# A first batch whose k stack is issued by ScalarE, with one clear and some loads moved

**Profile.** One profiled execution on the slowest core, in us unless ns is written; L12 is line 12 of the kernel. 1 busy time (PEld: TensorE's weight loads), 2 busy tenths in 40 slices (PEclk: granted clock), 3 DMA queues, 4 the chain that ended last, 5 costly groups with the idle time before them and its releaser, 6 DMA issues.

```text
span 475.2 us, 7382 instructions
## 1 busy us (share of the span) xinstructions
PE 366.9 (77%) x2368; PEld 133.2 (28%) x2368; DVE 299.3 (63%) x902; ACT 308.8 (65%) x389; POOL 196.6 (41%) x190
## 2 busy tenths in 40 slices
PE   3379899899899899899999999520126896888750
PEld 2213223223233233232233222100015553443330
DVE  4836758859859859859769554679986562441010
ACT  1179998999999999999998999325603342323220
POOL 5724215325324334334235102010007688888754
PEclk9969999999999999999999999855555999888895
DMA  4563303223233233133123200131002355554422
GB/s 113 152 232 83 98 1 100 61 80 89 60 88 82 57 102 80 50 108 83 46 81 87 70 25 1 46 98 59 1 0 78 106 116 104 106 96 75 87 22 22
DMA packets 41023, 36.16 MB, mean 76 GB/s; under 512 B 4460, under 2 KB 38540, under 8 KB 40724
## 3 DMA queue, kind: packets, MB, share of 16 engines
q1 hardware_dynamic: 34836, 29.20, 21.5%
q0 software_dynamic: 6144, 6.43, 8.2%
HBM read 14.33 MB, written 8.54 MB: 48 GB/s over the span
## 4 chain that ended last, share of the span: by engine, by line
PE 39%; DVE 20%; ACT 11%; POOL 11%; issue 10%; DMA 4%; SPq 2%; POOLq 1%; DVEq 0%; ACTq 0%
PE pv_ps L1446 15%; PE s_ps L1432 10%; ACT probs L469 10%; POOL out L715 7%; DVE qk_aug L1165 4%; POOL qk_aug L701 3%; PE m_ps L1456 2%; DVE k_rest L789 2%; PE m_ps L1367 2%; PE m_ps L1360 2%; PE pv_ps L1620 2%; PE m_ps L1344 2%; DVE k_part L791 2%; DMA qk_aug<-h_rows,idx_in 2%; PE s_ps L1597 1%
## 5 line engine op out<-in xcount | busy, mean ns | idle before, releaser
L469 ACT ACTIVATE probs<-s_ps 128x1024 f32<-128x1024 f32 x256 | 252.7, 1025 | 31.7 <-PE s_ps L1432 31.2
L1446 PE MATMUL pv_ps<-probs,v_aug 128*32 128x512 f32 x1024 | 137.4, 609 | 0.1
L1432 PE MATMUL s_ps<-qk_aug 64*128 64x512 bf16 x512 | 100.7, 392 | 16.7 <-ACT probs L469 8.1
L1432 PEld LDWEIGHTS s_ps<-qk_aug 64*128 64x128 bf16 x512 | 24.7, 93 | 155.5 <-ACT probs L469 119.6
L715 POOL DMA_INDIRECT out<-more,idx_out x32 | 52.9, 1654 | 14.3 <-issue 8.5
L701 POOL DMA_INDIRECT qk_aug<-h_rows,idx_in x32 | 34.6, 1081 | 56.6 <-issue 54.0
L873 DVE STREAM_TRANSPOSE pv_sb<-pv_ps 128x512 f32<-128x512 f32 x32 | 22.7, 710 | 26.0 <-PE pv_ps L1446 26.0
L586 POOL TENSOR_SCALAR ve<-mv 128x4 f32<-128x4 f32 x15 | 3.4, 230 | 71.3 <-DVE mv L759 70.3
L605 POOL CAST q_part<-qf 128x512 bf16<-128x512 f32 x7 | 7.5, 1068 | 60.0 <-DVE qf L782 60.0
L1620 PE MATMUL pv_ps<-probs,more 128*128 128x512 f32 x56 | 32.2, 724 | 0.0
L1446 PEld LDWEIGHTS pv_ps<-probs,v_aug 128*32 128x32 f32 x1024 | 20.2, 108 | 30.6 <-issue 29.3
(11 more groups left out here) (207 smaller groups left out, 552.9 us busy)
## 6 DMA issues: line engine op xcount, KB each, us to landing
qk_aug<-q_part SPq DMA_DIRECT2D x48, 128.0 KB, 2.4
qk_aug<-k_part SPq DMA_DIRECT2D x48, 128.0 KB, 2.4
h_rows<-h2e SPq DMA_DIRECT2D x8, 528.0 KB, 3.2
more<-in_w SPq DMA_DIRECT2D x16, 256.0 KB, 3.5
mod_b<-mod_rows SPq DMA_DIRECT2D x2, 1280.0 KB, 7.8
x_in_sb<-in_x SPq DMA_DIRECT2D x8, 256.0 KB, 3.2
out<-x SPq DMA_DIRECT2D x8, 256.0 KB, 2.3
qk_aug<-h_rows,idx_in POOLq DMA_INDIRECT x32, 2.8
```

The source lines that it names most:

```text
L469: nc.scalar.activation(probs[u % 4][:, 2 * half:2 * half + 2, :], s_ps[:, 2 * half:2 * half + 2, :], ACT.Exp).then_inc(s["exp_done"], 1)
L1432: ins = mm(s_ps[:, 2 * half + j, :], k_aug[b.par][rows_of, pair_of, kt * P:(kt + 1) * P], q_aug[b.par][rows_of, pair_of, :], start=True, s ...
L1446: ins = mm(pv_ps[32 * j:32 * j + VC, hg % 2, :], v_aug[b.par][:, kt, hg * HG + j, :], probs[u % 4][:, j, :], start=kt == 0, stop=kt == T - ...
```

**Old kernel.**

| what | us |
|---|---|
| time, median of 3 runs | 477.86 (477.23 to 477.94) |
| the profiled execution, its own time | 477.05 |
| the profiled execution, span of the profile | 475.2 |
| TensorE busy, all matmuls | 366.9 (77%) |
| ScalarE busy | 308.8 (65%) |
| VectorE busy | 299.3 (63%) |
| GpSimd busy | 196.6 (41%) |

**Reference program.**

```python
h = _layernorm(x, axis=-1) * (1 + ca) + sa          # x: 8 batches, 512 tokens, 128 wide
x = x + ga * attn(h, Wq, bq, Wk, bk, Wv, bv, Wo, bo)  # 16 heads of 8
h = _layernorm(x, axis=-1) * (1 + cb) + sb
x = x + gb * ffn(h, ...)                             # 8 experts, each takes its top 512 tokens

# attn: probs is softmax(Q K^T / sqrt(8)); key 0 is cut out, renormalised, and mixed in by half
intervened = probs.at[:, :, :, 0].set(0.0)
intervened = intervened / clip(intervened.sum(-1), 1e-9)
attn_out = (probs + 0.5 * (intervened - probs)) @ V
```

**Modification.**

- The sync engine issues only q's six stack DMAs of the first batch. ScalarE's queue issues k's six, behind its last activation of the prologue, each as its part is ready.
- GpSimd clears `q_aug[1]` behind `values(b0)` and no longer ahead of the split of k.
- The second piece of the constants is loaded ahead of the bias columns, with a semaphore to itself. The wide piece of `wmod` is loaded behind `wv` and `bv` as before, and is now counted with the late loads, for which its matmul waits.

```diff
--- before.py
+++ after.py
@@ -333,12 +333,14 @@
             def load_x(n):
                 sp.dma_start(x_in_sb[n][:, :, :], dram_tiles(x, n)).then_inc(x_in[n], 16)
 
-            def stack_qk(b):
+            def stack_qk(b, only=("q_split", "k_split")):
 
                 if b.at_least(2):
                     sp.wait_ge(s["st_done"], 2 * UNITS * (b.n - 1))
                     hold(sp)
                 for done, parts, part_of, stack in (("q_split", q_parts, Q_PART, q_aug), ("k_split", k_parts, K_PART, k_aug)):
+                    if done not in only:
+                        continue
                     for i, steps in enumerate(PART_STEPS):
                         sp.wait_ge(s[done], SPLIT * b.n + steps)
                         hold(sp)
@@ -366,14 +368,13 @@
                 sp.dma_start(dst, src).then_inc(s["mod_in"], 16)
             for dst, src in ((wq_sb[:, :], wq), (wk_sb[:, :], wk)):
                 sp.dma_start(dst, src).then_inc(s["w_in"], 16)
+            sp.dma_start(cst[:, P:C_N], consts[:, P:C_N]).then_inc(s["rest_in"], 16)
             for dst, src in ((cols[0:ROWS, 0:1], bq[0:P:2, :]), (cols[ROWS:P, 0:1], bq[1:P:2, :]),
                              (cols[0:ROWS, 1:2], bk[0:P:2, :]), (cols[ROWS:P, 1:2], bk[1:P:2, :])):
                 sp.dma_start(dst, src, allow_slow_non_contiguous=True).then_inc(s["cols_in"], 16)
             for dst, src in ((wv_sb[:, :], wv), (bv_b[:, :], bv.to_broadcast([P, D]))):
                 sp.dma_start(dst, src).then_inc(s["wv_in"], 16)
-            for dst, src in ((cst[:, P:C_N], consts[:, P:C_N]), (wmod_sb[:, 2 * D:6 * D], wmod[:, 2 * D:6 * D])):
-                sp.dma_start(dst, src).then_inc(s["rest_in"], 16)
-            for dst, src in ((wo_sb[:, :], wo), (bo_b[:, :], bo.to_broadcast([P, D])), (ws_sb[:, :], ws),
+            for dst, src in ((wmod_sb[:, 2 * D:6 * D], wmod[:, 2 * D:6 * D]), (wo_sb[:, :], wo), (bo_b[:, :], bo.to_broadcast([P, D])), (ws_sb[:, :], ws),
                              (bs_b[:, :], bs.to_broadcast([P, E])), (b1_sb[:, :, :], b1), (b2_sb[:, :], b2)):
                 sp.dma_start(dst, src).then_inc(s["late_in"], 16)
 
@@ -386,7 +387,7 @@
                 sp.dma_start(k_aug[i][SHIFT_TERM:P:ROWS, :, :], ones[:, :]).then_inc(ones_in[i], 16)
 
             stack_ones(0)
-            stack_qk(Batch(0, 0))
+            stack_qk(Batch(0, 0), only=("q_split",))
             stack_shift(Batch(0, 0))
 
             sp.wait_ge(s["mod_steps"], 6)
@@ -459,6 +460,14 @@
             nc.scalar.activation(k_sq[:, :], kf[:, :], ACT.Square).then_inc(s["sq_ready"], 1)
             nc.scalar.activation(k_parts[0][:, :], kf[:, :], ACT.Copy).then_inc(s["k_split"], 1)
 
+            act.wait_ge(stack_zeroed[0], 2)
+            for i, steps in enumerate(PART_STEPS):
+                act.wait_ge(s["k_split"], steps)
+                hold(act)
+                for t in range(TERMS):
+                    if K_PART[t] == i:
+                        act.dma_start(k_aug[0][t:P:STEP, :, :], k_parts[i][:, :]).then_inc(qk_in[0], 16)
+
             def body(b):
                 for u in range(UNITS):
                     g = UNITS * b.n + u
@@ -571,7 +580,7 @@
                 pool.wait_ge(s["v_zeroed"], i + 1)
                 nc.gpsimd.memset(v_aug[i][:, :, :, 2 * DK:2 * DK + 2], 1.0).then_inc(s["v_ones"], 1)
                 pool.wait_ge(s["v_ones"], 2 * i + 1)
-                pool.wait_ge(s["rest_in"], 32)
+                pool.wait_ge(s["rest_in"], 16)
                 nc.gpsimd.tensor_scalar(v_aug[i][:, 0, :, 2 * DK + 1], v_aug[i][:, 0, :, 2 * DK],
                                         cst[:, C_MASK:C_MASK + 1], None, ALU.mult).then_inc(s["v_ones"], 1)
 
@@ -646,7 +655,6 @@
             hold(pool)
             clear_values(0)
 
-            zero(q_aug[1], stack_zeroed[1])
 
             pool.wait_ge(s["k_split"], 1)
             hold(pool)
@@ -656,6 +664,7 @@
             pool.wait_ge(s["k_split"], 3)
             nc.gpsimd.tensor_tensor(k_parts[2][:, :], k_rest[:, :], k_parts[1][:, :], ALU.subtract).then_inc(s["k_split"], 1)
             values(b0)
+            zero(q_aug[1], stack_zeroed[1])
             clear_values(1)
             rstd(ve1, rs1, mv1, 1, "aggr1", "ve1_done", "rstd1")
             zero(k_aug[1], stack_zeroed[1])
@@ -976,7 +985,7 @@
             nc.vector.tensor_scalar(ca_t[:, :], m_ps[:, 1, B:2 * B], 1.0, None, ALU.add).then_inc(s["mod_t_read"], 1)
             dve.wait_ge(s["mod_t_read"], 2)
             modulate1(b0)
-            dve.wait_ge(s["rest_in"], 32)
+            dve.wait_ge(s["rest_in"], 16)
             for dst, c0, w in ((head, C_HEAD, 32), (blk, C_BLK, P), (low, C_LOW, P), (iota, C_IOTA, SR),
                                (col_b, C_COL, SC), (tile_b, C_TILE, TILES)):
                 nc.vector.tensor_copy(dst[:, :], cst[:, c0:c0 + w]).then_inc(s["cast_done"], 1)
@@ -1003,7 +1012,7 @@
             nc.vector.tensor_scalar(gates, gates, 4.0, 0.5, ALU.mult, ALU.max).then_inc(s["mod_steps"], 1)
             dve.wait_ge(s["mod_steps"], 4)
             nc.vector.tensor_tensor(gates, gates, sgn, ALU.mult).then_inc(s["mod_steps"], 1)
-            dve.wait_ge(s["late_in"], 96)
+            dve.wait_ge(s["late_in"], 112)
             dve.wait_ge(s["mod_steps"], 5)
             nc.vector.tensor_tensor(mod_rows[:, 4, :], mod_rows[:, 0, :], bo_b[0:B, :], ALU.mult).then_inc(s["mod_steps"], 1)
             ln1(Batch(0, 1))
@@ -1486,13 +1495,13 @@
             v_proj(b0, bank=0)
             pe.wait_ge(s["cast_done"], 6)
             bounds(b0, bank=1)
-            pe.wait_ge(s["rest_in"], 32)
+            pe.wait_ge(s["late_in"], 112)
             mm(pv_ps[0:B, 0, :], silu[:, 0, :], wmod_sb[:, 2 * D:6 * D], start=True, stop=True).then_inc(s["mod_row_done"], 1)
             row_maxima(b0)
             scores(b0, 0, 0)
             scores(b0, 0, 1)
             pe.wait_ge(s["mod_read"], 1)
-            pe.wait_ge(s["late_in"], 96)
+            pe.wait_ge(s["late_in"], 112)
             pe.wait_ge(s["v_ones"], 2)
 
             def body(b):
```

**Effect.** The kernel needs nearly the same time, 0.36% less.

| what | before | after |
|---|---|---|
| time, median of 20 runs each, us | 477.44 (476.86 to 479.19) | 475.72 (475.16 to 477.10) |
| ratio, with its 95% interval | 1 | 0.9964 (0.9957 to 0.9972) |
| the profiled execution, its own time, us | 477.05 | 476.46 |
| the profiled execution, span, us | 475.2 | 474.6 |
| first score starts, us from the span's start | 25.03 | 23.43 |

The kernel is faster by 0.36%, 1.72 us. The first score starts 1.60 us sooner; of that lead 1.48 us are there when the last batch is begun, and 1.27 us when routing starts. The two spans lie only 0.6 us apart because the profiled execution of after is among the slower of its 20 (0.74 us over their median) and that of before among the faster (0.39 us under). The lead shrinks behind the start of routing.

The account below looks back on a forecast made before the run. The prologue chain to the first score was taken to set the time: its last landing, 22.1 against 24.89, gives 2.8 us, so 477.86 - 2.8 is 475.1 us, range 474.0 to 476.7.

Parts of the forecast that it names:

- Attention keeps an earlier start: Attention behind the prologue: TensorE is busy 27.52 us of 29.00 and ScalarE 27.02, so an earlier start lasts to the end.
- The clear holds VectorE, and qf is 1 us late for it: Prologue: clearing q_aug[1] (12.29 to 14.09) holds VectorE's qf write; moved, qf ends near 13.1 instead of 14.14.
- k gains 0.85 us, bounded by its projection: Prologue, k chain: its projection ends only at 13.82, so kf starts near 13.9 instead of 14.74, gaining 0.85 us.
- The shift leaves as soon as it is made, near 19.8: Prologue: with k on ScalarE's queue the shift is issued near 19.8 instead of 22.82 and lands near 21.9.
- k's last DMA is issued in 0.65 us and lands 2.4 us later, so both stacks are there at 22.1: Prologue, ScalarE's queue: k's last part, ready at 19.0, takes about 0.65 us issue plus 2.4 landing, ending near 22.1.
- some tenths: Stack DMAs in the prologue: two queues at once may make them slower by some tenths.
- The moved clear delays the gates by 1 us and nothing waits: Clear at about 20 to 22 us may hold VectorE's gate steps 1 us; mod_b and batch 1's tokens have more slack.

**Why the prediction was right in its direction and too large in its size.**

Forecast was 475.1 us, 2.8 us less; measured were 475.72 and 1.72 us less. The main cause of the gain is the clear: moved alone, with loads and DMA queues as before, it made the kernel 1.2 us faster (ratio 0.9975, 0.9966 to 0.9984). The second cause is k's DMAs on ScalarE's queue, 0.6 us alone (ratio 0.9987, 0.9974 to 0.9999). The order of the loads brought nothing that the times show: with clear and loads together the ratio was 0.9976. By the prediction's terms the shares were the other way round: 0.85 us of its 2.8 came from the clear, through an earlier k, and the other 1.9 or so from the queue.

- **Attention keeps an earlier start: right.** TensorE leads by 1.60 us at the first score and by 1.48 at the last batch's first transpose.
- **The clear holds VectorE, and qf is 1 us late for it: right.** With the clear at 12.29 to 14.09, a cast of 8 columns took 1.88 us and qf's write, queued behind the casts, ended with the clear. With the clear moved alone the cast took 0.17 us and qf ended at 13.15; with the whole change at 12.96 (forecast 13.1). The Trainium skill says in "SBUF — State Buffer", section "Who interferes with whom", that VectorE in a two-port mode and GpSimd block each other for a whole instruction, and that casts can enter such a mode. The trace agrees: 1.88 us against 0.17.
- **k gains 0.85 us, bounded by its projection: right.** kf started at 13.93 (forecast 13.9) and k's last part was ready at 19.04 (19.0).
- **The shift leaves as soon as it is made, near 19.8: half a microsecond off.** Ahead of the shift VectorE loads a flag and jumps over a branch for large scores. That took 2.27 us instead of 1.73, since the load of the flag took 1.10 us instead of 0.55, and the shift was issued at 20.31. That isn't what the first score waited for.
- **k's last DMA is issued in 0.65 us and lands 2.4 us later, so both stacks are there at 22.1: this step failed.** Issued at 19.27, the DMA landed 4.12 us later, at 23.39, 1.3 us behind the forecast, and the first score with it. The term that was mis-sized is the landing, by 1.72 us. Luck hid 0.42 us of that: the 2.4 us are counted from the start of the issue, so the sum had the issue in it twice, and only 0.23 us lay between k's last part (19.04) and the start of the issue. The 2.4 us were a median over the whole run, and this DMA flies in a stretch unlike the rest. First, q's packets fly beside k's: from 17.4 to 20.0 us the DMA engines' share is 1.10, against 0.77 before. With three of q's six DMAs left out, the median landing of k's six on ScalarE's queue fell from 3.5 to 2.5 us. Second, 16 KB and 8 KB of code are fetched by DMA at 20.88 and 21.00 us, behind TensorE's and VectorE's jumps over the branch that isn't taken, and the last two shares of k's last DMA come 0.6 and 1.0 us behind all others. With the branch left out of the first batch, no code came there, and that DMA landed after 3.27 us; with three of q's DMAs left out instead, the fetch stayed and it landed after 3.83. So without the fetch 0.85 of the 1.72 us go, and with half of q's DMAs gone 0.29. The two overlap, no run leaves out both, and each figure is of one execution: the times of these two kernels (ratios 0.9956 and 0.9951 to the kernel before) aren't parted from the change's 0.9964. The prediction had allowed "some tenths" for the two queues and nothing for code.
- **The moved clear delays the gates by 1 us and nothing waits: right.** The modulation rows were stored at 25.65 instead of 24.70, and batch 1's first transpose stayed 10.2 us behind the first score.

On the second queue, the Trainium skill says in "DMA: Bandwidth & Descriptors", section "Issuing engines are not separate DMA queues", that DMAs of all issuing engines run on the same 16 DMA engines, and that several issuers save only the time of issue. The trace agrees as far as it goes: six issues less stand ahead of the shift, and the median landing of k's six DMAs was 3.5 us, against 2.8 in the kernel before, where they stood behind q's on the sync engine's queue.

A part of it could be seen ahead: the trace of before has the fetch too, and there the six stack DMAs of k in the first batch land after 2.8 us (median from 12.0 to 25.3 us), not 2.4. In the kernel before, leaving the branch out changed nothing that the times show (ratio 0.9999, 0.9982 to 1.0017): there the shift, behind all twelve stack DMAs, came last.

The single profiles bear less than the times here. With the queue alone, the clear alone, and the clear with the loads, the profiled executions were the slowest of their runs and show leads of 0.16, 0.87 and 0.41 us at the first score, where the ratios give 0.6, 1.2 and 1.15.

**What to carry to other kernels.**

That GpSimd is idle doesn't make a clear on it free: look at what VectorE casts or copies in the same microseconds, and put the clear where VectorE reads PSUM or waits. When DMA issues are moved to a second queue, don't take their landing from the median of the run: look for rows in that very stretch, allow for the packets that will fly beside them, and count from the start of the issue, so that the issue isn't added twice. And look for code fetches there: here code came through DMA just when the last data was on its way, and it came later when a large branch that isn't taken was left out.

**What the runs showed of the hardware that had not been expected.**

- The load of the flag and the jump over the untaken branch cost the engine time as well. VectorE stood 1.73 us before the memset of the shift in the kernel before, 2.27 us after the change, and 0.21 us when flag and branch were left out of the kernel after, as the row below shows. The load of the flag alone took 0.55 us in the three kernels with all stack DMAs on the sync engine's queue, and 0.81, 0.94 and 1.10 us in the three with k's on ScalarE's. Why it grows is not shown.

```profile
17.73 0.27 DVE L861 MEMSET shift<- 16x256 uint32 x1 [0.21 <-DVE flag L851]
```

- The Trainium skill says in "Runtime: NRT & Kernel Launch", section "Instruction fetch mechanics", that code is refilled in blocks of 16 KiB over a DMA queue of the engine's own, mostly hidden, and that a taken branch to code outside the blocks at hand forces a fetch. The runs agree on the block for one of the two packets (16 KB; the other had 8 KB). With the branch left out, no code came between 1 and 25 us; but the run had 22 packets of 16 KB either way, so whether the jump or the mere length of the code asked for it is not shown. Hidden it was not here: it took about 0.85 us of the first score's start in the execution profiled. VectorE itself had gone on at 20.02, before the packets of code at 20.88 and 21.00, so its own wait is not shown to be that fetch.
- While the code came, single DMA issues of the sync engine took longer, against about 0.60 us for the others: 1.18 us with the clear moved alone, 1.67 us with clear and loads moved, and 0.82 us in the kernel before. All three began while the 16 KB packet was in flight (20.08 to 21.02, 20.06 to 21.48 and 21.47 to 22.40 us) and ended 0.38 us behind it. Later in the runs some issues that begin during such a packet are not held. Why is not shown.
- Of VectorE's operations only some are held by a clear. Its read of PSUM at 20.22 us took 0.61 us under the clear that began at 20.03, and h_t at 9.10 us took 0.81 us under the clear of 7.96 to 9.77, no longer than in later batches (0.67 to 0.81); the gate step from SBUF to SBUF behind it waited through two clears, 2.85 us in all.
